# An encoder layer and a six-layer windowed-attention stack in one kernel: value products in two halves between transposes, and a new order of work on every engine in the stack

## What was changed

The work per tile stays the same, with the same tiles and buffers. The semaphores are split (q and k, and the two halves of v, each have their own). The project call does one 512-column half at a time, the score and value products are cut into four parts, out-projection and transposes into halves. Then each engine's order within a round is written anew. In TensorE's order the value products stand as parts 0 and 1, then nine transposes (4 of the probabilities, 4 of q, 1 of the feed-forward input), then parts 2 and 3; the four parts of the scores stand behind one another, now before the down-projection and before k's projection. The k projection has a values projection between its two halves. On VectorE the rotary products of the next q and the residual stand between the k work and the row maxima. On SyncE the load of the next layer's k and v weights comes one round later and behind the transfers of that round, `shift_mid` among them, which waits for VectorE's `residual`. The pipeline is one tile less deep for the input transfer.

```diff
-        def rounds(e, first, one_round):
-
-            for T in range(first, 0):
-                one_round(T, T % TPB, None)
+        def rounds(e, one_round):
+
+            for T in range(-4, 0):
+                one_round(T, T % TPB, None, None)
             with e.Fori(0, DEPTH) as L:
                 with e.Fori(0, BATCH - 1) as b:
                     for r in range(TPB):
-                        one_round((L * BATCH + b) * TPB + r, r, None)
+                        one_round((L * BATCH + b) * TPB + r, r, None, L)
                 for r in range(TPB):
-                    one_round((L * BATCH + (BATCH - 1)) * TPB + r, r, L)
+                    one_round((L * BATCH + (BATCH - 1)) * TPB + r, r, L, L)
 
         quads = lambda t: t.rearrange("p (j t) -> p j t", t=P)
         row = lambda t: H[:, t, :].rearrange("p a d -> p (a d)")
@@ -881,35 +882,41 @@
 
             return slice(T + off, T + off + 1) if isinstance(T, int) else bass.ds((T + off) % TILES, 1)
 
-        def pe_round(e, T, r, L):
-
-            def project(off, i):
+        def pe_round(e, T, r, L, layer):
+
+            def project(off, i, j):
 
                 t, s = T + off, (r + off) % 2
-                if i == 0:
+                if i == 0 and j == 0:
                     wait(e, "xsT_ready", t + 1)
-                    wait(e, "turned", 2 * t)
+                    wait(e, "k_squared", t)
+                    wait(e, "k_turned", t)
                     if L is not None and r + off == TPB:
                         e.wait_ge(S["q_load"], L * 16 + 32)
-                else:
-                    wait(e, "turned", 2 * t + 1)
+                    e.sem_inc(S["pe_step"], 1)
+                elif j == 0:
+                    wait(e, "q_squared", t + 1)
+                    wait(e, "q_turned", t + 1)
                     if L is not None and r + off == TPB:
                         e.wait_ge(S["kv_load"], L * 16 + 32)
-                e.sem_inc(S["pe_step"], 1)
-                for j in range(2):
-                    col = (2 * i + j) * 512
-                    x = e.matmul(PS_QK[:, 512 * j:512 * j + 512], TILE_T[s][:, :], Wqkv[:, col:col + 512], start=True, stop=True)
-                x.then_inc(S["qk_ps"], 1)
+                    e.sem_inc(S["pe_step"], 1)
+                col = (2 * i + j) * 512
+                x = e.matmul(PS_QK[:, 512 * j:512 * j + 512], TILE_T[s][:, :], Wqkv[:, col:col + 512], start=True, stop=True)
+                if j == 1:
+                    x.then_inc(S[("q_ps", "k_ps")[i]], 1)
+
...
-            def scores(off):
+
+            def scores(off, part):
 
                 t, s = T + off, (r + off) % 2
-                wait(e, "qkT_ready", 4 * t + 4)
-                e.sem_inc(S["pe_step"], 1)
-                for p in range(PAIRS):
+                if part == 0:
+                    wait(e, "q_copied", 2 * t + 2)
+                    wait(e, "k_copied", 2 * t + 2)
+                    wait(e, "k_before", t + 1)
+                    e.sem_inc(S["pe_step"], 1)
+                for p in (2 * part, 2 * part + 1):
                     for h in range(2):
                         for w in range(NWIN):
                             x = e.matmul(PS_ATT[WIN * w:WIN * w + WIN, 512 * h + SPAN * p:512 * h + SPAN * p + SPAN],
                                          Q_T[s][64 * h:64 * h + 64, p, WIN * w:WIN * w + WIN],
                                          K_T[s][64 * h:64 * h + 64, p, WIN * w:WIN * w + SPAN],
                                          start=False, stop=True, skip_group_check=True)
-                x.then_inc(S["s_ps"], 1)
+                if part == 3:
+                    x.then_inc(S["s_ps"], 1)
+
 
...
-            def pv(off, hb):
+
+            def pv(off, part):
 
                 t, s = T + off, (r + off) % 2
-                if hb == 0:
+                if part == 0:
                     wait(e, "v_spread%d" % s, parity_count(V_DMAS, t, s))
-                wait(e, "pt_ready", 2 * t + (hb + 1))
-                e.sem_inc(S["pe_step"], 1)
-                for p in range(4 * hb, 4 * hb + 4):
+                if part % 2 == 0:
+                    wait(e, "pt_ready", 2 * t + (part // 2 + 1))
+                    e.sem_inc(S["pe_step"], 1)
+                for p in (2 * part, 2 * part + 1):
                     for h in range(2):
                         for w in range(NWIN):
                             x = e.matmul(PS_ATT[WIN * w:WIN * w + WIN, 512 * h + DH * p:512 * h + DH * p + DH],
                                          PROBS_T[64 * h:64 * h + 64, p, WIN * w:WIN * w + WIN],
                                          V_WINDOWS[s][64 * h:64 * h + 64, w, DH * p:DH * p + DH],
                                          start=True, stop=True)
-                if hb == 1:
+                if part == 3:
                     x.then_inc(S["o_ps"], 1)
 
...
-            def o_transposes(off):
-
-                t = T + off
-                wait(e, "o_ready", t + 1)
-                e.sem_inc(S["pe_step"], 1)
-                for hb in range(2):
-                    for j in range(4):
-                        x = e.transpose(PS_ATT[:, 512 * hb + P * j:512 * hb + P * j + P],
-                                        ATT_OUT[:, 4 * hb + j, :, :].rearrange("p a k -> p (a k)"), IDENT[:, :])
-                    x.then_inc(S["ot_ps"], 1)
+
+            def o_transposes(off, hb):
+
+                t = T + off
+                if hb == 0:
+                    wait(e, "o_ready", t + 1)
+                    e.sem_inc(S["pe_step"], 1)
+                for j in range(4):
+                    x = e.transpose(PS_ATT[:, 512 * hb + P * j:512 * hb + P * j + P],
+                                    ATT_OUT[:, 4 * hb + j, :, :].rearrange("p a k -> p (a k)"), IDENT[:, :])
+                x.then_inc(S["ot_ps"], 1)
+
...
-            def out_project(off):
-
-                t = T + off
-                if L is not None and r + off == TPB:
-                    e.wait_ge(S["a_load"], L * 16 + 32)
-                for hb in range(2):
-                    wait(e, "ot_ready", 2 * t + (hb + 1))
-                    e.sem_inc(S["pe_step"], 1)
-                    for j in range(4 * hb, 4 * hb + 4):
-                        x = e.matmul(PS_MIX[1][:, 0:P], ATT_OUT_T[:, j, :], Wo[:, j, :], start=(j == 0), stop=(j == 7))
-                x.then_inc(S["wo_ps"], 1)
+                for j, (c, m) in enumerate(FFC):
+                    x = e.matmul(PS_MIX[i][0:m, P * j:P * j + P], W_UP[:, FF * i + c:FF * i + c + m], NORMED_T[:, :],
+                                 start=True, stop=True)
+                x.then_inc(S["up_ps%d" % i], 1)
+
+
+            def out_project(off, hb):
+
+                t = T + off
+                if hb == 0:
+                    if L is not None and r + off == TPB:
+                        e.wait_ge(S["a_load"], L * 16 + 32)
+                    wait(e, "xsT_ready", (t + 2) + 1)
+                    if isinstance(T, int):
+                        wait(e, "gelu_ready", 3 * (t - 1) + 3)
+                        wait(e, "v_ready1", (t + 1) + 1)
+                wait(e, "ot_ready", 2 * t + (hb + 1))
+                e.sem_inc(S["pe_step"], 1)
+                for j in range(4 * hb, 4 * hb + 4):
+                    x = e.matmul(PS_MIX[1][:, 0:P], ATT_OUT_T[:, j, :], Wo[:, j, :], start=(j == 0), stop=(j == 7))
+                if hb == 1:
+                    x.then_inc(S["wo_ps"], 1)
+
...
+                if isinstance(T, int):
+                    wait(e, "xnT_ready", t + 1)
+                    wait(e, "v_ready0", (t + 2) + 1)
                 wait(e, "hp_ready", t + 1)
                 e.sem_inc(S["pe_step"], 1)
                 for j in range(3):
                     x = e.matmul(PS_MIX[0][:, 0:P], HIDDEN_T[:, j, :], W_DOWN[:, j, :], start=(j == 0), stop=(j == 2))
                 x.then_inc(S["ff_ps"], 1)
 
+
             deep = lambda off: not isinstance(T, int) or T + off >= 0
+            if deep(1):
+                p_transposes(1, 0)
             if deep(2):
-                scores(2)
+                values(2, 0)
+            if deep(1):
+                pv(1, 0)
+                pv(1, 1)
+                p_transposes(1, 1)
+            if deep(2):
+                qk_transposes(2, 0, 0)
+            if deep(0):
+                xn_transpose(0)
+            if deep(1):
+                pv(1, 2)
+                pv(1, 3)
+            if deep(0):
+                ff_up(0, 1)
+                ff_up(0, 0)
+            if deep(2):
+                qk_transposes(2, 0, 1)
             if deep(3):
-                project(3, 1)
-                values(3, 0)
+                enter(3)
+            if deep(1):
+                o_transposes(1, 0)
+                o_transposes(1, 1)
+            if deep(3):
+                project(3, 0, 0)
+                project(3, 0, 1)
+            if deep(1):
+                out_project(1, 0)
+            if deep(2):
+                qk_transposes(2, 1, 0)
+                qk_transposes(2, 1, 1)
```

(247 more changed lines are left out.)

111 lines of the change are left out of this document (69 added, 42 removed).

## The program it belongs to

```python
def attn_layer(x, Wqkv, qs, ksc, Wo):
    q, k, v = split_heads(x @ Wqkv)
    q = l2norm(q) * qs
    k = l2norm(k) * ksc
    q = q * cos * scale + rotate_half(q) * sin * scale
    k = k * cos * inv + rotate_half(k) * sin * inv
    out = local_attention(q, k, v)      # softmax(q k^T * 8, masked) v, per window
    return merge_heads(out) @ Wo
def ffn_layer(x, g, bln, W1, b1, W2, b2):
    xn = (x - mu) / jnp.sqrt(var + 1e-05) * g + bln
    a, gate = jnp.split(xn @ W1 + b1, 2, -1)
    return a * jax.nn.gelu(gate, approximate=False) @ W2 + b2
for i in range(6):
    x = attn_layer(shift_tokens(x), Wqkv[i], q_scale[i], k_scale[i], Wo[i]) + x
    x = ffn_layer(shift_tokens(x), ln_g[i], ln_b[i], W1[i], b1[i], W2[i], b2[i]) + x
```

## Where the time went without the edit

| | us |
|---|---|
| median of 3 timed runs | 6660.79 (6642.75 to 6661.42) |
| the profiled execution's own time | 6617.36 |
| its span in the profile | 6614.6 |
| busy: PE | 5148.7 (78%) |
| busy: DVE (VectorE) | 5147.0 (78%) |
| busy: ACT (ScalarE) | 3466.0 (52%) |
| busy: POOL (GpSimd) | 2411.6 (36%) |
| from 0 to 2450 us | the encoder layer |
| from about 2450 us to the end | the stack, 196 rounds with the four that fill the pipeline |

### Profiler output for the unedited kernel

The page is one execution under the profiler, slowest core; times in us unless marked ns, Lnnn a source line. Parts: engine busy times, 40 slices in busy tenths (PEclk is TensorE's granted clock), DMA queues, the critical chain, the costliest instruction groups (busy, mean ns, idle before and its releaser), DMA issues.

```text
span 6614.6 us, 191105 instructions
## 1 busy us (share of the span) xinstructions
PE 5148.7 (78%) x76690; PEld 3438.1 (52%) x76885; DVE 5147.0 (78%) x8424; ACT 3466.0 (52%) x5388; POOL 2411.6 (36%) x2366
## 2 busy tenths in 40 slices
PE   6856875786587558888888888888888888888887
PEld 2244134224413436666666666666666666666665
DVE  5676768566676868888888888888888888888888
ACT  3571464257146425555555555555555555555555
POOL 1050013004001334444444444444444444444444
PEclk8897798689779889999999999999999999999999
DMA  1000000000000022222222222222222222222223
GB/s 41 10 2 17 10 4 1 20 10 1 15 10 6 1 56 58 58 55 71 56 53 57 65 61 57 56 65 63 53 57 59 68 58 55 55 73 52 57 58 80
DMA packets 261734, 281.45 MB, mean 43 GB/s; under 512 B 132171, under 2 KB 147493, under 8 KB 259878
## 3 DMA queue, kind: packets, MB, share of 16 engines
q1 hardware_dynamic: 260902, 269.26, 15.9%
HBM read 36.93 MB, written 8.39 MB: 7 GB/s over the span
## 4 chain that ended last, share of the span: by engine, by line
PE 24%; DVE 14%; issue 11%; POOL 9%; DVEq 4%; ACT 2%; POOLq 1%; DMA 0%; SPq 0%; ACTq 0%
PE b_PS_QK L901 6%; POOL b_TURN_COS L1367 3%; POOL b_INV_NORM L1360 3%; PE b_PS_TR L998 3%; DVE b_ATT_OUT L1260 2%; DVE b_TURN_COS L1200 2%; PE b_PS_MIX L1032 2%; PE b_PS_ATT L931 2%; POOL b_RSTD L1373 2%; PE b_PS_ATT L970 2%; DVE b_SQUARE_SUM L1187 2%; PE b_PS_MIX L1019 2%; PE b_PS_MIX L946 2%; DVEq L1258 2%; DVE b_ROW_SUM L1248 2%
## 5 line engine op out<-in xcount | busy, mean ns | idle before, releaser
L1360 POOL TENSOR_TENSOR b_INV_NORM<-b_SQUARE_SUM,b_NHALF 128x16 f32<-128x16 f32 x391 | 1148.1, 2936 | 57.5
L901 PE MATMUL b_PS_QK<-b_Wqkv,b_TILE_T 128*128 128x512 f32 x1564 | 825.6, 651 | 129.0 <-DVE b_TURN_COS L1200 105.2
L628 DVE TENSOR_REDUCE a_MAX_HALF<-a_PS_MAX 128x1 f32<-128x512 f32 x1024 | 642.9, 684 | 246.2 <-PE a_PS_MAX L288 227.6
L498 ACT ACTIVATE a_PROBS_T<-a_PS_WIDE 128x1024 f32<-128x1024 f32 x512 | 513.0, 1025 | 549.9 <-PE a_PS_WIDE L310 546.9
L1358 POOL TENSOR_SCALAR b_SQUARE_SUM<-b_SQUARE_SUM 128x16 f32<-128x16 f32 x391 | 98.9, 253 | 1856.2 <-DVE b_SQUARE_SUM L1187 1856.2
L1121 ACT ACTIVATE b_PROBS<-b_SHIFTED 128x1024 f32<-128x1024 f32 x194 | 205.0, 1057 | 849.0 <-DVE b_SHIFTED L1238 849.0
L288 PE MATMUL a_PS_MAX<-a_K_PACK,a_Q_PACK 64*128 64x512 bf16 x1024 | 430.4, 442 | 181.2 <-DVE a_MAX_HALF L628 164.7
L1092 ACT ACTIVATE b_SQUARES<-b_PS_QK 128x1024 f32<-128x1024 f32 x391 | 401.7, 1027 | 258.3 <-PE b_PS_QK L901 258.3
L1187 DVE TENSOR_REDUCE b_SQUARE_SUM<-b_SQUARES 128x16 f32<-128x1024 f32 x391 | 466.0, 1192 | 90.5 <-ACT b_SQUARES L1092 90.3
L1210 DVE TENSOR_TENSOR b_TURN_SIN<-b_PS_QK,b_ROPE 128x512 f32<-128x512 f32 x782 | 499.6, 680 | 0.7
L271 PE MATMUL a_PS_MAX<-a_PROBS_T,a_IDENT_BF 128*128 128x128 bf16 x5120 | 317.5, 223 | 233.5 <-DVE a_PROBS_T L547 233.5
(11 more groups left out here) (204 smaller groups left out, 11353.6 us busy)
## 6 DMA issues: line engine op xcount, KB each, us to landing
b_V_WINDOWS<-b_V_ROWS SPq DMA_DIRECT2D x1170, 128.0 KB
b_V_WINDOWS<-b_V_ROWS SPq DMA_DIRECT2D x780, 64.0 KB
b_Wqkv<-wqkv_dram SPq DMA_DIRECT2D x7, 1024.0 KB, 5.1
b_SHIFTED_IN<-b_H SPq DMA_DIRECT2D x197, 32.0 KB
b_SHIFTED_IN<-b_H SPq DMA_DIRECT2D x197, 31.8 KB
b_MID<-b_MID SPq DMA_DIRECT2D x194, 31.8 KB
parts_dram<-a_QK_PARTS SPq DMA_DIRECT2D x24, 256.0 KB, 2.5
a_Q_PACK<-parts_dram SPq DMA_DIRECT2D x384, 16.0 KB
```

The lines of the kernel that those rows point to most:

```text
L498: e.activation(PROBS_T[:, u % 8, :], PS_WIDE[u % 2][:, :], ACT.Exp, scale=AD ** -0.5).then_inc(S["exp"], 1)
L628: e.tensor_reduce(MAX_HALF[:, a, qt, h:h + 1], PS_MAX[h][:, :], AX.X, ALU.max).then_inc(S["mx_red"], 1)
L901: x = e.matmul(PS_QK[:, 512 * j:512 * j + 512], TILE_T[s][:, :], Wqkv[:, col:col + 512], start=True, stop=True)
L1360: e.tensor_tensor(INV_NORM[:, i, :], SQUARE_SUM[:, i, :], NHALF[:, :], ALU.pow).then_inc(S["rn_ready"], 1)
```

## Forecast, written ahead of the run

Neither VectorE nor TensorE was taken as full; they wait in turns. From 6660.8 us, 240 us of recovered waits came off and 36 us for the weight load went on: 6457 us, predicted as 6460, between 6290 and 6690.

## On the chip

Slower: a run takes 1.8% more time than it did.

The changed kernel takes 6779.28 us (median of 4 runs, 6773.09 to 6789.25) against 6651.77 us for the kernel before (median of 4 runs, 6627.58 to 6661.42): ratio 1.0184, 95% interval 1.0161 to 1.0208. It is slower by 1.8%; the forecast was 3% faster.

The account below looks back on a forecast made before the run.

Parts of the forecast that it names:

- The row maxima: VectorE's wait for TensorE's scores, 1.3 us a round; covered by rotary products and residual, about half (0.65 us) expected back.
- The attention output behind the split value products: VectorE's wait for TensorE's value products, 0.6 us a round; with their run broken by nine transposes, 0.5 us expected back.
- The squares: VectorE's wait for the squares, 0.3 us a round; a third of it, 0.1 us a round, expected back.
- The k and v weights: Their load stands behind the round's residual, close to the next k projection: 6 us lost in each of six layers, 36 us.
- The strongest way to the other side: Tighter coupling of attention and rotary work exposes TensorE's hidden stalls, no wait recovered: 0.5 us more a round, about 6793 us.
- The stalls without a releaser: TensorE idle inside scores (41.4 us) and value products (35.0 us), about 2 us a round; splitting gives late instructions time.

## Review

### Why the prediction was wrong

**The main cause.** The change writes a second semaphore wait ahead of ScalarE's exponentials and of its gates. Ahead of each of these two steps a table load of 1.28 us is put in automatically. With one wait in the source, the wait is on the activation and the load runs while ScalarE waits; with two, the one written last becomes an instruction of its own ahead of the load, and the load runs only behind it. In this kernel that is the wait for the input that comes last. With the two waits of each pair written in the opposite order, and nothing else changed, the loads run early again and the kernel takes 6391 us instead of 6779: 388 us, three times the loss of 128 us against the kernel before (6652). That is 2.0 us a round over 192 rounds, of the 2.56 that the two loads last. The same two extra waits put into the kernel before cost it 160 us. On TensorE the loss shows as waits for the exponentials and the gates, 555.0 us against 26.5 before.

The Trainium skill, page "ScalarE: Activation LUTs", section "What ACT_TABLE_LOAD costs", gives 1283 ns for the load, which agrees with the 1.28 us here. It adds a drain of about 1380 ns for each switch; here the exponentials start 1.29 us after the load begins (4520.20 to 4521.49), so no such drain shows, and the measurement decides.

**The step that failed.** The forecast summed waits of VectorE that would shrink and one weight load that would come late. It put ScalarE, which was 52% busy, at nothing and gave no reason. "The change removes no work" is right, but it took for granted that a table load hidden in a wait stays hidden. The two late loads cost 388 us, where the sum had a net gain of 204. The full diff has the two new waits (`pt_ps` ahead of `sub_ready`, `hp_ready` ahead of `up_ps1`), in lines that the printed one leaves out. The page before had the other half: the 849.0 us that ScalarE idles at the exponentials are booked on the activation, so its table load is early; in the page after, 1063.3 us are booked on the load.

**The row maxima (0.65 us a round expected back).** Right in kind and size: in 845 us the wait went from 51.7 us in 39 rounds to 20.4 in 37, so 0.8 us a round. With the loads hidden it is 127.6 us over the whole span against 252.5, 0.65 us a round.

**The attention output behind the split value products (0.5 us a round, 96 us).** Right in kind and near in size: the wait went from 25.1 us in 39 rounds to 8.6 in 37, 0.4 us a round. But the order of the value products is worth more than this wait. With the value products in one run again, behind the nine transposes, the kernel with the hidden table loads takes 262 us longer. TensorE idles 182 us more in stalls without a releaser inside the value products and right behind them, and is busy 61 us more for the same matmuls, at a lower granted clock (0.94 against 0.98 from 2450 to 6340 us). The rest, net, comes from the place in the round, which that run moves as well; length and place of the run were not tried apart.

**The squares (a third of 0.3 us back).** Wrong way: 13.4 us became 71.4 in 845 us, and 90.3 became 359.1 over the whole span. With the table loads hidden the wait is 84.3 us, so its growth comes from the late loads; of the gain that was forecast for it (0.1 us a round) a third is there even then.

**The k and v weights (36 us lost).** Right in kind, a little small: TensorE waits 45.7 us for them, 6 times, up to 7.7 us. With the load issued ahead of the transfer that waits for the residual, the time falls by about 40 us (from 0.9603 to 0.9543 of the kernel before).

**The strongest way to the other side.** It gave 6793 us, close to 6779, by a mechanism that did not happen: stalls of the small products that come to light with no wait recovered. These stalls fell, from 370.7 to 172.5 us over the span. Its 0.5 us a round was no sum of rows either, as 76.4 us in 39 rounds are 2.0 us a round. That the number fits is chance.

**The account.** TensorE's idle and busy time before and after, over the span: exponentials +265.9, gates +262.6, weight load +45.7, wait for the transposed probabilities +36.3; stalls in the small products -198.2, rotary products -111.1, stall at the feed-forward transpose -84.7, busy time -56.2 (the granted clock of the 845 us rose from 0.95 to 0.97). These sum to +160 us (smaller ones are left out); the spans differ by 158.7. The 528 us of the first two are more than the 388 us that the late loads cost, because a late load also shortens other waits: in the kernel before, the two extra waits alone took the wait for the rotary products from 105.2 to 4.0 us and the stall at the feed-forward transpose from 84.7 to 4.6. Against the 6391 us of the kernel with hidden loads, the forecast of 6457 us is 66 us too high.

**The stalls without a releaser.** The forecast took them for late instructions, and the traces bear it out. All 775 stalls of over 1 us inside the small products, in the eight kernels of this case, end 1.17 to 1.69 us after a transfer of 16384 bytes in the queue of instructions has landed; of random moments in the stack, 8% lie 1.1 to 1.7 us behind a landing. The Trainium skill, page "Runtime: NRT & Kernel Launch", section "Instruction fetch mechanics", says that instructions come in blocks of 256 through a transfer queue of their own. The trace agrees: in 3890 us of the stack before it has 127352 instructions of TensorE to 529 such transfers, 241 each. A run of 128 small products is 256 instructions with its weight loads, and TensorE works one off in about 1.5 us.

**What stays open.** No run changes the fetch alone, so its part is read from the traces and not from an experiment. Open too is how much of the gain comes from the 9 transposes between the two halves of the value products, and how much from the place of the first half.

### What to carry to other kernels

Ahead of an activation that switches the table, keep a single wait, or look in the built order at which wait stands ahead of the automatic table load: the semaphore that arrives last must be on the activation, behind the load. In this kernel that meant writing it first of the two. A redundant wait on a semaphore long reached is not free when it changes what stands behind what. When an order is laid out anew, follow the chain of one round through every engine, the half-busy ones too, and give each table load a place in it; price a long TensorE stall with the half-rate matmuls behind it; and where a long run of small matmuls stalls for nothing that a semaphore shows, look whether instruction transfers land just before the stalls end.

### What the hardware did that I had not expected

A table load that stands behind a wait costs its full 1.28 us behind the input, though it needs nothing of it: the exponentials begin 1.36 us after their input instead of 0.04.

TensorE's stalls in runs of small products end at an almost fixed delay, 1.17 to 1.69 us, after a transfer of instructions has landed, in 775 of 775 cases.

Such stalls seem to cost more than their length. With undivided value products TensorE idled 182 us more in them and 102 us more at the feed-forward transpose, and was busy 61 us more for the same matmuls; after one idle time of 2.95 us the granted clock stood at 0.50 for the next 4 us. The Trainium skill, page "TensorE: Matmul & The Clock Gate", section "HAM oscillation — how this bites in real kernels", describes the same fall back to the half rate when waits for transfers stand between bursts of matmuls; these rows agree.
